# Graph attention layer: the whole program in one block, with a forward-only softmax in two parts between the score groups and the message groups

### What is the reference?

```python
h = relu(layernorm(x))
Q, K, V = (h @ Wq), (h @ Wk), (h @ Wv)                 # per head: 32 features
scores = einsum('ehd,ehd->eh', Q[dst], K[src]) * SCALE  # 12,500 edges x 8 heads
attn_max = zeros.at[dst].max(scores)
w = exp(scores - attn_max[dst])
attn_sum = zeros.at[dst].add(w)
w = w / (attn_sum[dst] + 1e-08)
out = zeros.at[dst].add(V[src] * w)                    # one row per node
out = out @ Wo_w + Wo_b
out = layernorm(h + out) * ln1_g + ln1_b
ffn = gelu(out @ ffn_w1 + ffn_b1) @ ffn_w2 + ffn_b2
return x + layernorm(out + ffn) * ln2_g + ln2_b
```

### Which lines change?

The three blocks become one, so that each engine goes from its score program to its message program with no barrier between. The softmax is rewritten without backward scans: for each edge, the running maximum and the running sum of its segment give two coefficients, a factor on the message (b) and a factor on the running total before it (a), and the message scan takes the a coefficients where it took the flags of continued segments. The edges are dealt with in two parts, groups 0 to 12 and 13 to 24. Part 1 is made in ten pieces behind score groups 14 to 23, part 2 in ten pieces behind message groups 1 to 10. Carries between lanes go through DRAM in small DMAs (a hop: column out, row in) instead of through TensorE. TensorE spreads both coefficients, each as a high and a low part, and the message loop has one bank pair for each of them. The ring of gathered rows has three groups instead of four; the message constants and the loads of its small inputs move into the score stage. The arithmetic of the node stage stays as it was. The core of the diff, with the indentation of the new file (lines that start with @@ say where):

```diff
+G1 = 13
+L1, L2 = G1 * GR // SC, (EG - G1) * GR // SC
+LW = max(L1, L2)
+XG = 3
...
-    xg = [[sb(f"a_x{n}{r}", [P, GT, D]) for r in range(4)] for n in ("d", "s")]
+    xg = [[sb(f"a_x{n}{r}", [P, GT, D]) for r in range(XG)] for n in ("d", "s")]
...
@@ score stage, sync
+            softmax.load(sp)
+            messages.load(sp)
+            sp.wait_ge(bias_in, 16)
+            softmax.hop_flags(sp)
...
+                if s == EG - 1:
+                    messages.first_loads(sp)
...
+                if s == G1:
+                    for r in range(2):
+                        sp.wait_ge(stored[r], 16 * GT * ((G1 + 1 - r) // 2))
+                    softmax.load_scores(sp, 0)
+                for k in softmax.DURING_SCORES.get(s, ()):
+                    softmax.hop(sp, 0, k)
@@ score stage, gpsimd
+                if g == 1:
+                    messages.constants(pool)
@@ score stage, vector
...
+            softmax.flags(dve)
...
+                if s == 6:
+                    messages.weights(dve)
+                for k in softmax.DURING_SCORES.get(s, ()):
+                    softmax.vector(dve, 0, k)
@@ score stage, scalar (in its loop over s)
+                if s == EG - 1:
+                    messages.casts(act, 0)
+                    messages.casts(act, 1)
...
+                if s == softmax.EXP_DURING_SCORES:
+                    softmax.scalar(act, 0)
-def softmax_stage(nc, dst_windows, score_dram, alpha_dram, cont_dram):
...
+class Softmax:
+
+    DURING_SCORES = {14: (0,), 15: (1,), 16: (2,), 17: (3,), 18: (4,), 19: (5,), 20: (6,), 21: (7,), 22: (8,), 23: (9,)}
+    EXP_DURING_SCORES = 17
+    DURING_MESSAGES = {1: (0,), 2: (1,), 3: (2,), 4: (3,), 5: (4,), 6: (5,), 7: (6,), 8: (7,), 9: (8,), 10: (9,)}
+    EXP_DURING_MESSAGES = 3
...
+    def part(self, p):
+
+        return ((0, 0, L1), (G1 * GR, L1, L2))[p]
...
+    def flags(self, dve):
+        nc, cont, flag, dst = self.nc, self.cont, self.flag, self.dst
+        dve.wait_ge(self.windows_in, 16)
+        for p in range(2):
+            _, at, n = self.part(p)
+            w = at + p
+            self.done(dve, nc.vector.tensor_tensor(cont[:, at:at + n], dst[:, w + 1:w + n + 1], dst[:, w:w + n], ALU.is_equal))
+            nc.vector.tensor_tensor_scan(flag[:, at:at + n], cont[:, at:at + n], cont[:, at:at + n], 1.0, ALU.mult, ALU.min)\
+                .then_inc(self.flag_done, 1)
+        dve.wait_ge(self.flag_done, 2)
+        nc.vector.tensor_copy(self.top_col[:], flag[:, 0:1]).then_inc(self.shared.places_free, 1)
...
+    def to_rows(self, sp, column, rows, landed):
+
+        hop = self.hop_dram[self.hops:self.hops + 1, :]
+        self.hops += 1
+        sp.dma_start(hop.rearrange("o (p q) -> (o p) q", q=1), column).then_inc(self.hopped, 16)
+        sp.wait_ge(self.hopped, 16 * self.hops)
+        sp.dma_start(rows, hop.rearrange("o (h c) -> (o h) c", c=SC)).then_inc(landed, 16)
...
+    def hop_flags(self, sp):
+        sp.wait_ge(self.flag_done, 2)
+        for p in range(2):
+            _, at, n = self.part(p)
+            self.to_rows(sp, self.flag[:, at + n - 1:at + n], self.all_flags[p][:], self.flags_in)
+
+    def load_scores(self, sp, p):
+        first, _, n = self.part(p)
+        sp.dma_start(self.lane[:, 0:n], self.score_dram[:, bass.ds(first, SC * n)].rearrange("h (c e) -> h c e", c=SC))\
+          .then_inc(self.score_in, 16)
+
+    def hop(self, sp, p, k):
+        first, _, n = self.part(p)
+        if k == 0:
+            sp.wait_ge(self.local_max, p + 1)
+            self.to_rows(sp, self.local[:, n - 1:n], self.row_max[:], self.row_in)
+        elif k == 1:
+            sp.wait_ge(self.top_done, p + 1)
+            self.to_column(sp, self.top[p][:, 0:SC], self.top_col[:], self.col_in)
+        elif k == 3:
+            sp.wait_ge(self.local_sum, p + 1)
+            self.to_rows(sp, self.local[:, n - 1:n], self.row_sum[:], self.row_in)
+        elif k == 4:
+            sp.wait_ge(self.base_done, p + 1)
+            self.to_column(sp, self.base[p][:, 0:SC], self.base_col[:], self.col_in)
+        elif k == 9:
+            sp.wait_ge(self.split_done, 4 * (p + 1))
+            for r, part in enumerate((self.b_hi[:, 0:n].bitcast(f32), self.lane[:, 0:n], self.a_hi[:, 0:n].bitcast(f32), self.fall[:, 0:n])):
+                sp.dma_start(self.ab_dram[r * H:(r + 1) * H, bass.ds(first, SC * n)].rearrange("h (c e) -> h c e", c=SC), part)\
+                  .then_inc(self.shared.ab_out, 16)
+
+    def vector(self, dve, p, k):
+        nc = self.nc
+        _, at, n = self.part(p)
+        cont, flag = self.cont[:, at:at + n], self.flag[:, at:at + n]
+        lane, local, fall, keep = self.lane[:, 0:n], self.local[:, 0:n], self.fall[:, 0:n], self.keep[:, 0:n]
+        top_of, sum_of, top, base = self.top_of, self.sum_of, self.top[p], self.base[p]
...
+        if k == 0:
+            dve.wait_ge(self.score_in, 16 * (p + 1))
+            nc.vector.tensor_tensor_scan(local, cont, lane, 0.0, ALU.mult, ALU.max).then_inc(self.local_max, 1)
+        elif k == 1:
+            dve.wait_ge(self.flags_in, 32)
+            dve.wait_ge(self.row_in, 16 * (2 * p + 1))
+            if p == 0:
+                done(nc.vector.memset(top[:, 0:1], 0.0))
+            else:
+                done(nc.vector.tensor_copy(top[:, 0:1], self.top[0][:, SC:SC + 1]))
+            nc.vector.tensor_tensor_scan(top[:, 1:SC + 1], self.all_flags[p][:], self.row_max[:], top[:, 0:1],
+                                         ALU.mult, ALU.max).then_inc(self.top_done, 1)
+            dve.wait_ge(self.top_done, p + 1)
+            done(nc.vector.tensor_tensor(self.drop[:], top[:, 0:SC], top[:, 1:SC + 1], ALU.subtract))
+            done(nc.vector.tensor_scalar(self.drop[:], self.drop[:], 0.0, None, ALU.min))
+        elif k == 2:
+            dve.wait_ge(self.col_in, 16 * (2 * p + 1))
+            nc.vector.tensor_copy(top_of[:, 0:1], self.top_col[:])
+            done(nc.vector.scalar_tensor_tensor(top_of[:, 1:n + 1], flag, self.top_col[:, 0:1], local, ALU.mult, ALU.max))
+            done(nc.vector.tensor_tensor(fall, top_of[:, 0:n], top_of[:, 1:n + 1], ALU.subtract))
+            nc.vector.tensor_tensor(lane, lane, top_of[:, 1:n + 1], ALU.subtract).then_inc(self.shifted, 1)
+            nc.vector.tensor_scalar(fall, fall, 0.0, None, ALU.min).then_inc(self.shifted, 1)
+        elif k == 3:
+            dve.wait_ge(self.exp_done, 3 * (p + 1))
+            done(nc.vector.tensor_tensor(self.row_keep[:], self.drop[:], self.all_flags[p][:], ALU.mult))
+            done(nc.vector.tensor_tensor(keep, cont, fall, ALU.mult))
+            nc.vector.tensor_tensor_scan(local, keep, lane, 0.0, ALU.mult, ALU.add).then_inc(self.local_sum, 1)
+        elif k == 4:
+            dve.wait_ge(self.row_in, 16 * (2 * p + 2))
+            if p == 0:
+                done(nc.vector.memset(base[:, 0:1], 0.0))
+            else:
+                done(nc.vector.tensor_copy(base[:, 0:1], self.base[0][:, SC:SC + 1]))
+            nc.vector.tensor_tensor_scan(base[:, 1:SC + 1], self.row_keep[:], self.row_sum[:], base[:, 0:1],
+                                         ALU.mult, ALU.add).then_inc(self.base_done, 1)
+        elif k == 5:
+            dve.wait_ge(self.col_in, 16 * (2 * p + 2))
+            nc.vector.tensor_copy(sum_of[:, 0:1], self.base_col[:])
+            done(nc.vector.tensor_tensor_scan(sum_of[:, 1:n + 1], keep, lane, self.base_col[:, 0:1], ALU.mult, ALU.add))
+            done(nc.vector.tensor_scalar(sum_of[:, 0:n + 1], sum_of[:, 0:n + 1], SUM_EPS, None, ALU.add))
+        elif k in (6, 7):
+            half = slice(0, n // 2) if k == 6 else slice(n // 2, n)
+            done(nc.vector.reciprocal(local[:, half], sum_of[:, 1:n + 1][:, half]))
+        elif k == 8:
+            done(nc.vector.tensor_tensor(fall, keep, sum_of[:, 0:n], ALU.mult))
+            done(nc.vector.tensor_tensor(lane, lane, local, ALU.mult))
+            done(nc.vector.tensor_tensor(fall, fall, local, ALU.mult))
+        elif k == 9:
+            if p == 1:
+                dve.wait_ge(self.shared.ab_out, 64)
+            nc.vector.tensor_copy(self.b_hi[:, 0:n], lane).then_inc(self.split_done, 1)
+            nc.vector.tensor_copy(self.a_hi[:, 0:n], fall).then_inc(self.split_done, 1)
+            dve.wait_ge(self.split_done, 4 * p + 2)
+            nc.vector.tensor_tensor(lane, lane, self.b_hi[:, 0:n].bitcast(f32), ALU.subtract).then_inc(self.split_done, 1)
+            nc.vector.tensor_tensor(fall, fall, self.a_hi[:, 0:n].bitcast(f32), ALU.subtract).then_inc(self.split_done, 1)
+
+    def scalar(self, act, p):
+        nc = self.nc
+        _, _, n = self.part(p)
+        act.wait_ge(self.shifted, 2 * (p + 1))
+        for tile in (self.lane[:, 0:n], self.fall[:, 0:n], self.drop[:]):
+            nc.scalar.activation(tile, tile, ACT.Exp).then_inc(self.exp_done, 1)
+
@@ message and node stage
+    def first_loads(sp):
+        sp.wait_ge(shared.ab_out, 64)
+        for side in range(2):
```

(71 more changed lines are left out.)

### Where does the old version spend its time?

How to read it: one execution, slowest core, us unless ns; L and a number is a source line. 1 busy time by engine, 2 the same in 40 slices (tenths; PEclk the granted TensorE clock), 3 DMA queues, 4 the chain that set the end, 5 groups by cost and what they waited for, 6 DMA issues and landing times.

```text
span 1867.5 us, 31133 instructions
## 1 busy us (share of the span) xinstructions
PE 1654.2 (89%) x10451; PEld 1472.1 (79%) x10451; DVE 1526.0 (82%) x4610; ACT 1295.7 (69%) x2369; POOL 1293.5 (69%) x1301
## 2 busy tenths in 40 slices
PE   1577787792697979999999999999999999999997
PEld 1567776691475769999999999999999999999997
DVE  1465555575584459999999999999999999999997
ACT  1355555570121458888888888888888888888884
POOL 7355444400287768888888888888888888888883
PEclk7799989995697989999999999999999999999999
DMA  5266666661363357777777777777777777777762
GB/s 161 84 218 210 207 205 207 197 192 62 99 206 121 116 112 171 181 176 173 174 179 169 170 181 177 174 174 176 172 172 177 180 172 174 175 176 171 173 147 68
DMA packets 133619, 309.48 MB, mean 166 GB/s; under 512 B 14622, under 2 KB 69614, under 8 KB 133460
## 3 DMA queue, kind: packets, MB, share of 16 engines
q0 software_dynamic: 42624, 139.33, 36.6%
q1 hardware_dynamic: 90836, 168.17, 27.5%
HBM read 140.66 MB, written 118.20 MB: 139 GB/s over the span
## 4 chain that ended last, share of the span: by engine, by line
PE 64%; DMA 0%; DVE 0%; POOL 0%; issue 0%; ACT 0%; DVEq 0%; POOLq 0%; ACTq 0%
PE low_banks L750 30%; PE Y L761 29%; PE low_banks L737 5%; DMA vt<-agg_scratch 0%; POOL agg_scratch L1060 0%; ACT vt L979 0%; DMA agg_scratch<-c_rows,c_row_of 0%; DVE d_y_stats L903 0%; DVE d_zt_lo L872 0%; DVE d_zx_stats L914 0%; ACT d_zt_hi L1009 0%; DVE vt L895 0%; DVE Y L883 0%; POOL d_zx_rstd L1105 0%; DVEq L637 0%
## 5 line engine op out<-in xcount | busy, mean ns | idle before, releaser
L761 PE MATMUL Y<-d_w_hi,d_act_hi 128*128 128x256 f32 x1568 | 455.2, 290 | 0.0
L761 PE MATMUL Y<-d_w_hi,d_act_lo 128*128 128x256 f32 x1568 | 437.8, 279 | 0.0
L761 PE MATMUL Y<-d_w_lo,d_act_hi 128*128 128x256 f32 x1568 | 437.2, 279 | 0.0
L979 ACT ACTIVATE vt<-vt,d_zx_nmr,d_zx_rstd 128x256 f32<-128x256 f32 x392 | 223.7, 595 | 148.0 <-POOL d_zx_nmr L1108 148.0
L750 PE MATMUL low_banks<-d_zt_hi,d_w_hi 128*128 128x512 f32 x784 | 311.0, 397 | 1.4 <-DVE d_zt_lo L872 1.4
L750 PE MATMUL low_banks<-d_zt_lo,d_w_hi 128*128 128x512 f32 x784 | 310.9, 397 | 0.0
L750 PE MATMUL low_banks<-d_zt_hi,d_w_lo 128*128 128x512 f32 x784 | 310.8, 396 | 0.0
L761 PEld LDWEIGHTS Y<-d_w_hi,d_act_lo 128*128 128x128 f32 x1568 | 295.3, 188 | 0.0
L761 PEld LDWEIGHTS Y<-d_w_hi,d_act_hi 128*128 128x128 f32 x1568 | 295.1, 188 | 0.0
L761 PEld LDWEIGHTS Y<-d_w_lo,d_act_hi 128*128 128x128 f32 x1568 | 294.8, 188 | 0.0
L1090 POOL TENSOR_TENSOR vt<-vt,d_g_row 128x1024 f32<-128x1024 f32 x98 | 287.7, 2936 | 4.4 <-ACT vt L979 4.4
(11 more groups left out here) (176 smaller groups left out, 3735.5 us busy)
## 6 DMA issues: line engine op xcount, KB each, us to landing
agg_scratch<-a_bias_row SPq DMA_DIRECT2D x50, 1024.0 KB
vt<-in_x SPq DMA_DIRECT2D x98, 512.0 KB
vt<-agg_scratch POOLq DMA_DIRECT2D x98, 512.0 KB, 5.5
vt<-vt POOLq DMA_DIRECT2D x98, 512.0 KB, 7.4
out<-vt SPq DMA_DIRECT2D x98, 512.0 KB, 2.9
c_cont<-cont_scratch SPq DMA_DIRECT2D x25, 256.0 KB
a_xd<-in_x,a_idx POOLq DMA_INDIRECT x100
a_xs<-in_x,a_idx POOLq DMA_INDIRECT x100
```

The lines of the kernel that those rows point to most:

```text
L761: ins = nc.tensor.matmul(Y[s % 2][:, j, :], a[:, c, j * P:(j + 1) * P], w[:, c, :], start=False, stop=(c == KF - 1 and w is w2_lo), skip_g ...
L979: ins = nc.scalar.activation(zn[gz % 2][:, j, :], z[gz % ZR][:, j, :], ACT.Identity, bias=zx_nmr[:, at % NR, 0, j:j + 1], scale=zx_rstd[:, ...
```

### What were the times without the change?

| | us |
|---|---|
| time, median of 3 runs (lowest to highest) | 1870.28 (1869.47 to 1870.77) |
| the profiled execution, own time / span | 1869.22 / 1867.5 |
| TensorE busy in the span | 1654.2 (89%) |
| VectorE / ScalarE / GpSimd busy | 1526.0 / 1295.7 / 1293.5 |
| from 50 to 395 (345 us): TensorE / VectorE busy, granted clock | 266.23 / 206.28, 0.91 |
| from 395 to 480 (85 us): the same | 39.67 / 49.91, 0.69 |
| from 500 to 560 (60 us): the same | 59.02 / 51.68, 1.00 |
| from 560 to 620 (60 us): the same | 44.16 / 32.13, 0.77 |
| from 740 to 1860 (1120 us): the same | 1117.70 / 1087.82, 1.00 |

### What happened to the run time?

The edit saved 2.4% of the run time.

The changed kernel takes 1825.93 us (median of 8 runs, 1817.92 to 1832.69), the kernel before 1869.73 us beside it (1865.22 to 1871.71): a ratio of 0.9764, 95% interval 0.9744 to 0.9784. That is 44 us faster; the forecast was 1811 us, a gain of 59.

The account below looks back on a forecast made before the run. Little runs in parallel before the first scatter; scatters then run almost without pause and the node stage follows, so an earlier first scatter moves the end. 68 - 5 - 4 = 59 us gained, 1870 - 59 = 1811 us, range 1796 to 1829.

Parts of the forecast that it names:

- The mechanism: Between last score group and first scatter: the serial softmax stretch goes, first scatter near 433 instead of 501.6, 68 us gained.
- 8 us from the end of the scores to the first scatter: Joint of score and message stages: 8 us counted from the last score group to the first scatter.
- The message stage: 4 us forecast: Message stage: with part 2 and its round trips it may pace a little behind the scatters, 4 us given back.
- the second spread: Message stage, TensorE: two coefficients spread instead of one, the 19.4 us of matmuls double, 0.8 us more a group.
- the bad case that the forecast named: Hops stall in-order VectorE, message loop at 9 us a group instead of 6.1: 72 us back, 1879 us; slower 0.04.
- The score groups: 5 us forecast: Score stage: part 1 puts some 13 us on VectorE in ten groups, most fits into its waits, 5 us given back.

### Why was the prediction right in direction and too hopeful in size?

**The mechanism held.** The forecast was that the serial softmax between the last score group and the first scatter leaves the path, and that the node stage behind the scatters moves up by as much. The stretch fell from 78.3 to 25.0 us, and the stage behind the last scatter stayed as long (1215.2 and 1216.0 us). This is the main cause of the 44 us: with all softmax pieces put back between the two stages, in the same one block and with the same forward scans, the kernel took 1911 us in one run, 85 us more than the changed kernel. So it is the overlap that gains; the rewritten softmax taken alone is slower than the old one (113.7 us against 65.0 us from the last head sum to the first message product), mostly by its hops, the round trips through DRAM that carry values between lanes (52.8 us of waiting on VectorE in that run, against 8.1 us for the old carries by way of TensorE).

**The term that was mis-sized most: 8 us from the end of the scores to the first scatter.** From the end of the last head sum (the reduction that ends the last score group), 423.1 us, it was 23.8 us. In the kernel before, 13.25 us had already passed between the first message product (488.31) and the first scatter (501.56); the changed kernel needs 13.4. The forecast left these out although both times stood in its rows. Ahead of the product come 10.4 us in which VectorE waits: the coefficients of part 1, finished at 418.3, are stored, loaded and cast before the first spread can run. With part 1 of the softmax (the part made during the score groups) finished one score group earlier the stretch between head sum and product shrank from 11.6 to 7.3 us, so 4.3 us of it are this way through memory; the message stage of that run was 3.6 us longer, so little of it reached the end. What holds the rest was not isolated.

**The message stage: 4 us forecast, 9.0 us measured.** The forecast named the second spread and the round trips. The round trips are most of it: with the four hops of part 2 (the part made during the message groups) left out, the scatters took 152.3 us instead of 159.8 (157.6 to 163.4 in other runs with the hops), and the kernel 1813.5 us instead of 1825.9 (two other variants with the hops, in the same series, took 1818.0 and 1819.5). The hops hold the message groups in two ways, and no run takes away one of them alone. SyncE issues hops and coefficient loads in one program, and waits 7 us for a column to land before it issues the load that the next group needs. And VectorE, whose program has the pieces between the message groups, stood 7.65 and 4.20 us at its own waits for the hops of the sums, with message products behind them; this is a small part of the bad case that the forecast named, in which hops stall VectorE and the stage takes 9 us a group. What the second spread costs stays open: without the hops GpSimd still waited 17.7 us for rows within the stage, against 4.9 in the kernel before, and the stage came out nearly as short as before also because the scatters had become shorter (1016 against 1183 ns).

**The score groups: 5 us forecast, 13.8 us measured.** Without the pieces of the softmax between them they took 354.2 us instead of 361.9, 7.7 us less; in other runs that kept the pieces the same stretch took 356 to 361 us, so the pieces cost 2 to 8 us. The smaller ring of gathered rows, tried alone in the kernel before, accounts for 3.1 us (351.2 against 348.1). The rest, 3 us or more, stays unassigned.

**What was not forecast at all: the scores start 15.2 us earlier.** It hid the loss in the score groups. The ring alone, changed from four groups to three in the kernel before, brought the first head sum from 75.2 to 64.7 us; neither a later place for the constants nor earlier table fills, each tried alone, took the gain of the changed kernel away (59.1 and 60.3 us for the first head sum, against 60.0). The remaining 5 us can be seen, though not their cause: while the first gathers are issued ScalarE stands still, and the changed kernel with its constants later does the first cast of group 0 ahead of this standstill (32.40), the kernel before with the smaller ring behind it (48.36). That is 4.0 of the 5.7 us between these two; the standstill also ends 1.6 us earlier.

Summed: 53.3 us gained at the joint and 15.2 us at the start, 13.8 us lost in the score groups, 9.0 in the message stage and 0.8 behind it make 44.9 us in the profiles. The forecast's 59 us came from a larger gain at the joint and smaller losses. That the time lies within the range of 1796 to 1829 us is luck: without the gain at the start, which the forecast did not have, the same sum gives some 30 us, a time near 1840.

### What carries over to other kernels?

When a serial stretch is put into the gaps of its neighbours, count what stays of it: the first result of the new stage still has its own pipeline to fill (13.4 us here), and a value that is finished behind the last group of one stage still has to travel to the next. Look at what else a program issues behind a wait before the wait is put into it: here a 7 us wait on SyncE delayed loads that had nothing to do with it, and VectorE's waits for the same round trips (7.65 and 4.20 us) held message products whose inputs were ready. And divide the spans of both kernels at the same few events before looking for causes: the 15 us gained at the start and the 14 us lost in the score groups would have been missed in the total.

### What did the runs show of the hardware?

The shape of a small store can decide its time. With the DMA engines 1% busy (423 to 431 us), in the run with the whole softmax between the stages, a column of one number from each of 128 partitions was on its way for 7.1 us (issued at 423.30, the load behind it at 430.38), and 8 rows of 16 numbers, the same 512 bytes, for 1.1 us (433.66 to 434.80). Whether the 128 partitions or the 4-byte runs make the difference was not separated.

```profile
423.30 0.35 SPq L427 DMA_DIRECT2D hop_scratch<-b_local  x1
430.38 0.28 SPq L429 DMA_DIRECT2D b_row_max<-hop_scratch  x1
433.66 0.26 SPq L435 DMA_DIRECT2D hop_scratch<-b_top  x1
434.80 0.34 SPq L437 DMA_DIRECT2D b_top_col<-hop_scratch  x1
```

What else is on its way counts as well: in the changed kernel the same 8 rows took 5.7 us (478.13 to 483.87), issued 2 us behind three loads of 512 KB from SyncE, with the DMA engines 76% busy (478 to 484 us).

The Trainium skill ("DMA: Bandwidth & Descriptors", section "Anatomy of one DMA") gives a fixed cost of about 2.0 us for a DMA from GpSimd's queue, nearly independent of what it moves. On SyncE's queue here the row store lies below that and the column store far above it, so for such stores the figure is not to be carried over.

While GpSimd issues gathers one behind the other at the start, ScalarE stands still, and the profile puts the wait down to another core or an unknown queue: 33.07 us in the kernel before, where the last of 40 gathers starts at 52.36 us, and 22.55 us with the smaller ring, where the last of 32 starts at 42.40; it goes on 6.5 and 6.0 us later. In the changed kernel with its constants later it stands 13.25 us, until 3.4 us behind the start of the last of 32. What it waits for is not shown by any run here.
